# A transformer block on one core: another order of every engine's pieces, and the global attention added inside a TensorE accumulation

## The diff under test

The pieces of a pass are put in another order on TensorE, ScalarE, VectorE and GpSimd, and the bank uses are listed in the new order. The addition `og` and its use of bank Y0 are gone. In its place `out_turned` does two matmuls into one accumulation in Y1: the global part with its operands exchanged, so that it comes out turned, and `ol` against the identity. VectorE's division waits for the accumulation of two tiles earlier before it writes `ol` again. GpSimd's `add_bias` waits for the last residual addition of two sequences earlier. The diff adds two functions to the kernel, `whole` and `warm`, that no line of it calls; they are left out below.

```diff
@@ -77,9 +77,9 @@
 
 
 USES = {
-    "T": "e_xt b_nt a_xt g_gate b_lg g_loc g_gmt a_bias e_bias c_ot0 c_ot1 c_ot2 c_ot3 b_pgt b_vg".split(),
-    "Y0": "b_q b_v0 c_og0 a_exp0 c_wo0 c_og1 a_exp1 c_wo1 e_exp0 c_og2 a_exp2 c_wo2 e_exp1 c_og3 a_exp3 c_wo3 e_exp2 e_exp3".split(),
-    "Y1": "b_k b_v1 c_bt0 a_exp0 c_bt1 a_exp1 e_exp0 c_bt2 a_exp2 e_exp1 c_bt3 a_exp3 e_exp2 e_exp3".split(),
+    "T": "a_xt b_nt e_xt g_gate b_lg c_ot0 g_loc g_gmt a_bias e_bias c_ot1 c_ot2 c_ot3 b_pgt b_vg".split(),
+    "Y0": "b_q b_v0 a_exp0 e_exp0 e_exp1 c_wo0 a_exp1 c_wo1 a_exp2 c_wo2 a_exp3 c_wo3 e_exp2 e_exp3".split(),
+    "Y1": "b_k b_v1 c_bt0 a_exp0 e_exp0 e_exp1 c_bt1 a_exp1 c_bt2 a_exp2 c_bt3 a_exp3 e_exp2 e_exp3".split(),
     "O": "c_o0 c_o1 c_o2 c_o3 b_mt0 b_mt1".split(),
     "S0": "c_s0 c_s2 c_s4 c_s6 b_s0 b_s2 b_s4 b_s6".split(),
     "S1": "c_s1 c_s3 c_s5 c_s7 b_s1 b_s3 b_s5 b_s7".split(),
...
@@ -461,6 +464,8 @@
             def add_bias(r):
 
                 pb = r.buf("b")
+                if r.ran("b", 2):
+                    pool.wait_ge(read["Y0"], r.emptied("Y0", "c_wo3", 1))
                 pool.wait_ge(sems["x1_ready"], r.nth("x1_ready", TILES, "b"))
                 nc.gpsimd.tensor_tensor(x1b[pb][:, :, :], x1[pb][:, :, :], bout_s[:, :].unsqueeze(1).broadcast_to([P, TILES, P]), ALU.add)\
                     .then_inc(sems["x1b_ready"], 1)
...
@@ -503,27 +508,24 @@
 
             def body(r):
                 p, a, b, d, e = (s in r.stages for s in "pabde")
-                if b:
-                    add_bias(r)
                 if p:
                     rsqrt(r, 0, "p")
+                if b:
+                    add_bias(r)
+                if e:
+                    combine_all(r, "e", 0)
+                    combine_all(r, "e", 1)
+                if a:
+                    combine(r, 0)
+                    combine(r, 1)
+                    combine(r, 2)
+                    combine(r, 3)
+                    rsqrt(r, 1, "a")
                 if r.i == 0:
                     second_buffers()
-                if a:
-                    combine(r, 0)
-                    combine(r, 1)
-                if e:
-                    combine_all(r, "e", 0)
-                if a:
-                    combine(r, 2)
-                if e:
-                    combine_all(r, "e", 1)
-                if a:
-                    combine(r, 3)
                 if d:
                     rsqrt(r, 2, "d")
                 if a:
-                    rsqrt(r, 1, "a")
                     hold(r, 1, "a")
                 if e:
                     combine_all(r, "e", 2)
...
@@ -693,18 +704,15 @@
                     last = nc.tensor.transpose(T[:, j * P:(j + 1) * P], osb[t % 2][:, j * P:(j + 1) * P], ident)
                 last.then_inc(full["T"], 1)
 
-            def global_out(r, t):
-
-                pe.wait_ge(read["Y0"], r.claim("Y0", f"c_og{t}"))
+            def out_turned(r, t):
+
                 pb = r.buf("c")
-                nc.tensor.matmul(Y0[:, 0:P], pgt[pb][:, t * P:(t + 1) * P], vge[pb][:, :, :].rearrange("p h d -> p (h d)"), start=True,
-                                 stop=True, skip_group_check=True).then_inc(full["Y0"], 1)
-
-            def out_turned(r, t):
-
-                pe.wait_ge(read["Y0"], r.emptied("Y0", f"c_og{t}"))
+                pe.wait_ge(read["T"], r.emptied("T", f"c_ot{t}"))
                 pe.wait_ge(read["Y1"], r.claim("Y1", f"c_bt{t}"))
-                nc.tensor.transpose(Y1[:, 0:P], og[t % 2][:, :], ident).then_inc(full["Y1"], 1)
+                nc.tensor.matmul(Y1[:, 0:P], vge[pb][:, :, :].rearrange("p h d -> p (h d)"), pgt[pb][:, t * P:(t + 1) * P], start=True,
+                                 stop=False, skip_group_check=True)
+                nc.tensor.matmul(Y1[:, 0:P], ol[t % 2][:, :, :].rearrange("p h d -> p (h d)"), ident, start=False, stop=True,
+                                 skip_group_check=True).then_inc(full["Y1"], 1)
 
             def project(r, t):
 
...
@@ -717,117 +725,105 @@
                 g, a, b, c, e = (s in r.stages for s in "gabce")
                 if c:
                     logits(r, "c", 0)
+                if a:
+                    turn(r, 0, "a_xt", "a")
+                if c:
+                    logits(r, "c", 1)
+                if b:
+                    turn(r, 1, "b_nt", "b")
+                if c:
+                    logits(r, "c", 2)
                 if e:
                     turn(r, 2, "e_xt", "e")
-                if c:
-                    logits(r, "c", 1)
-                if b:
-                    turn(r, 1, "b_nt", "b")
-                if c:
-                    weigh(r, 0)
-                if a:
-                    turn(r, 0, "a_xt", "a")
                 if b:
                     q_k(r)
                 if g:
                     gate(r)
-                if c:
-                    logits(r, "c", 2)
                 if b:
                     values(r)
                 if c:
+                    weigh(r, 0)
                     weigh(r, 1)
+                if b:
+                    global_logits(r)
+                if c:
                     logits(r, "c", 3)
-                if b:
-                    global_logits(r)
-                if c:
+                    logits(r, "c", 4)
                     weigh(r, 2)
-                    logits(r, "c", 4)
+                    weighed_turned(r, 0)
+                    logits(r, "c", 5)
+                    weigh(r, 3)
                 if g:
                     locations(r)
                 if c:
-                    weigh(r, 3)
-                    logits(r, "c", 5)
+                    out_turned(r, 0)
+                    logits(r, "c", 6)
+                    weigh(r, 4)
                 if g:
                     gates_turned(r)
                 if c:
-                    weigh(r, 4)
+                    logits(r, "c", 7)
+                    weigh(r, 5)
                 if a:
                     bias(r, 0, "a")
-                if c:
-                    logits(r, "c", 6)
+                    experts(r, 0, "a", 0)
                 if e:
                     bias(r, 1, "e")
-                if c:
-                    weigh(r, 5)
-                    weighed_turned(r, 0)
-                    logits(r, "c", 7)
-                    global_out(r, 0)
-                    weigh(r, 6)
-                    out_turned(r, 0)
-                if a:
-                    experts(r, 0, "a", 0)
-                if c:
-                    weigh(r, 7)
+                if b:
+                    logits(r, "b", 0)
+                if e:
+                    experts(r, 1, "e", 0)
+                if c:
                     weighed_turned(r, 1)
-                    project(r, 0)
-                if b:
-                    logits(r, "b", 0)
-                if c:
-                    global_out(r, 1)
                 if b:
                     logits(r, "b", 1)
-                if c:
-                    out_turned(r, 1)
-                if a:
-                    experts(r, 0, "a", 1)
-                if c:
-                    weighed_turned(r, 2)
-                    project(r, 1)
-                if b:
                     logits(r, "b", 2)
                 if e:
-                    experts(r, 1, "e", 0)
+                    experts(r, 1, "e", 1)
+                if c:
+                    weigh(r, 6)
+                    weighed_turned(r, 2)
+                    weigh(r, 7)
+                    project(r, 0)
                 if b:
                     logits(r, "b", 3)
                 if c:
-                    global_out(r, 2)
+                    out_turned(r, 1)
+                if a:
+                    experts(r, 0, "a", 1)
+                if c:
+                    weighed_turned(r, 3)
                 if b:
                     logits(r, "b", 4)
                 if c:
+                    project(r, 1)
+                if b:
+                    maxima_turned(r, 0)
+                if c:
                     out_turned(r, 2)
                 if a:
                     experts(r, 0, "a", 2)
-                if c:
-                    weighed_turned(r, 3)
+                if b:
+                    global_turned(r)
+                    logits(r, "b", 5)
+                if c:
                     project(r, 2)
-                if b:
-                    logits(r, "b", 5)
-                if e:
-                    experts(r, 1, "e", 1)
-                if b:
-                    maxima_turned(r, 0)
+                    out_turned(r, 3)
+                if a:
+                    experts(r, 0, "a", 3)
+                if b:
                     logits(r, "b", 6)
                 if c:
-                    global_out(r, 3)
+                    project(r, 3)
                 if b:
                     logits(r, "b", 7)
-                if c:
-                    out_turned(r, 3)
-                if a:
-                    experts(r, 0, "a", 3)
-                if c:
```

(249 more changed lines are left out.)

29 lines of the change are left out of this document (10 added, 19 removed).

## The computation

```python
x = x + 0.5 * ffn(layernorm(x))
x = x + attn(layernorm(x))
x = x + 0.5 * ffn(layernorm(x))      # x: 8 sequences of 512 tokens of 128 channels

# ffn: eight experts, 128 x 128 each, one per token; an expert takes at most 512 tokens
probs = softmax(xt @ wg); idx = argmax(probs)
mask = one_hot(idx) * (cumsum(one_hot(idx)) - one_hot(idx) < C)
out = sum_e gate_e * (xt @ W[e].T + b[e])

# attn: 16 heads of 8 channels
attn_local  = softmax(q @ k.T * scale)   # a window of 64 keys about each query
attn_global = softmax(q @ kg.T * scale)  # kg, vg: every 64th token
out = (attn_local @ v + attn_global @ vg) @ w_out + b_out
```

## Where the time went without the edit

| what | value |
|---|---|
| time, median of 3 (us) | 496.01 |
| time of the profiled execution (us) | 496.61 |
| span of the profile (us) | 494.8 |
| TensorE (PE) matmul, busy | 369.1 us, 75% |
| TensorE weight load (PEld), busy | 245.0 us, 50% |
| VectorE (DVE), busy | 329.8 us, 67% |
| ScalarE (ACT), busy | 253.6 us, 51% |
| GpSimd (POOL), busy | 175.2 us, 35% |
| chain that ended last, by engine | DVE 36%, PE 33%, ACT 18%, issue 10%, POOL 2% |
| granted TensorE clock | 0.932 |

### Profiler output for the unedited kernel

How to read it: one execution, slowest core, us unless ns; L and a number is a source line. 1 busy time by engine, 2 the same in 40 slices (tenths; PEclk the granted TensorE clock), 3 DMA queues, 4 the chain that set the end, 5 groups by cost and what they waited for, 6 DMA issues and landing times.

```text
span 494.8 us, 11599 instructions
## 1 busy us (share of the span) xinstructions
PE 369.1 (75%) x4387; PEld 245.0 (50%) x4387; DVE 329.8 (67%) x1001; ACT 253.6 (51%) x600; POOL 175.2 (35%) x255
## 2 busy tenths in 40 slices
PE   0645665987688878887889888888888876768664
PEld 0213333754475546554755465556555556555221
DVE  5672687479667876688557946884578554973553
ACT  0232323752484578457744676558635872265323
POOL 3353024022402573246403760277016720230325
PEclk9995788899799999999969998999899997999979
DMA  5600871370044005400450018000900063000000
GB/s 165 163 0 0 158 183 22 107 84 1 4 130 60 2 3 133 77 1 5 117 92 1 1 37 154 1 3 3 185 3 1 4 134 55 1 21 8 1 21 22
DMA packets 26723, 26.75 MB, mean 54 GB/s; under 512 B 3884, under 2 KB 22380, under 8 KB 26668
## 3 DMA queue, kind: packets, MB, share of 16 engines
q1 hardware_dynamic: 26668, 26.01, 25.1%
HBM read 17.09 MB, written 8.91 MB: 53 GB/s over the span
## 4 chain that ended last, share of the span: by engine, by line
DVE 36%; PE 33%; ACT 18%; issue 10%; POOL 2%; DVEq 0%; POOLq 0%; ACTq 0%
ACT scaled L865 9%; DVE rmax L1216 6%; PE bank_O L684 4%; PE bank_T L589 4%; PE bank_Y L610 3%; PE bank_Y L601 3%; ACT pr L880 3%; PE bank_S L665 3%; DVE acc L1145 3%; PE bank_Y L603 2%; PE bank_Y L602 2%; PE bank_T L547 2%; PE bank_T L693 2%; DVE acc L1128 2%; DVE xt_lo L1075 2%
## 5 line engine op out<-in xcount | busy, mean ns | idle before, releaser
L865 ACT ACTIVATE scaled<-bank_Y,gms 128x128 f32<-128x128 f32 x336 | 93.6, 375 | 99.9 <-PE bank_Y L603 99.8
L665 PE MATMUL bank_S<-qx,ks 114*128 114x128 f16 (+1 forms) x1024 | 83.0, 227 | 12.4 <-DVE rmax L1216 9.4
L665 PEld LDWEIGHTS bank_S<-qx,ks 114*128 114x128 f16 (+1 forms) x1024 | 68.2, 102 | 27.5 <-DVE rmax L1216 11.8
L1216 DVE TRANSPOSE_TENSOR_REDUCE rmax<-bank_S 128x32 f32<-128x1024 f32 x64 | 77.7, 1233 | 0.0
L880 ACT ACTIVATE pr<-bank_S 128x1024 f32<-128x1024 f32 x64 | 65.4, 1023 | 17.1 <-PE bank_S L665 17.1
L601 PE MATMUL bank_Y<-we_hi,xt_lo 128*128 128x512 f16 x128 | 51.1, 399 | 18.1 <-DVE odd L1145 5.2
L471 POOL TENSOR_TENSOR twos<-scaled 128x256 f32<-128x256 f32 x32 | 23.3, 729 | 108.0 <-ACT scaled L865 108.0
L459 POOL TENSOR_TENSOR rstd<-ve,mhalf 128x4 f32<-128x4 f32 x24 | 24.5, 1021 | 101.8 <-DVE ve L1047 101.2
L684 PE MATMUL bank_O<-pr,va 128*9 128x64 f32 x2048 | 45.2, 232 | 16.5 <-ACT osb L933 9.6
L602 PE MATMUL bank_Y<-we_hi,xt_hi 128*128 128x512 f16 x128 | 50.9, 398 | 0.0
L603 PE MATMUL bank_Y<-we_lo,xt_hi 128*128 128x512 f16 x128 | 50.5, 394 | 0.0
(11 more groups left out here) (118 smaller groups left out, 700.1 us busy)
## 6 DMA issues: line engine op xcount, KB each, us to landing
ks<-k_parts SPq DMA_DIRECT2D x16, 384.0 KB, 7.9
k_parts<-k SPq DMA_DIRECT2D x8, 432.0 KB, 2.8
q_parts<-q SPq DMA_DIRECT2D x8, 384.0 KB, 2.4
qx<-q_parts SPq DMA_DIRECT2D x16, 192.0 KB
ks<-in_k_rows SPq DMA_DIRECT2D x2, 1056.0 KB
qx<-in_q_rows SPq DMA_DIRECT2D x2, 1056.0 KB
x<-in_x SPq DMA_DIRECT2D x8, 256.0 KB, 4.2
out<-y SPq DMA_DIRECT2D x8, 256.0 KB, 7.7
```

What stands on the lines that cost most here:

```text
L665: last = nc.tensor.matmul(bank[s][:, c * P:(c + 1) * P], ks[pb][0:rows, c, n % 2, (n // 2) * P:(n // 2 + 1) * P], qx[pb][0:rows, c, :, n * ...
L865: last = nc.scalar.activation(scaled[f][:, t % 2, slot, :], bank[n][:, (e - first) * P:(e - first + 1) * P], ACT.Copy, scale=gms[:, t, f, ...
L1216: nc.vector.tensor_reduce(rmax[:, n // 4, :, n % 4, :], bank[s][:, :].rearrange("p (h v q) -> p h v q", v=2, q=32), AX.X, ALU.max, apply_t ...
```

## Forecast, written ahead of the run

In-order queues handing over banks Y0 and Y1 set the pass, with no engine full. Terms of 1.2 and 1.5 us, 2.7 us a pass over eight passes, 21.6 us, took 496 to 474 us, range 454 to 495.

## On the chip

The edit saved 7.9% of the run time.

The kernel after took 457.61 us (median of 4 executions, 454.40 to 461.87), the kernel before beside it 496.81 us. The ratio is 0.921, with a 95% interval of 0.912 to 0.929: 7.9% faster. Ratios here leave out executions that a slower state of the chip disturbed, so they can differ a little from the ratio of two medians.

What follows compares the result with a forecast made beforehand.

Steps and rivals of the forecast that it cites:

- the two terms of the sum: Removing og, 1.2 us a pass, and an earlier nt at the pass boundary, about 1.5 us; together 2.7 us a pass.
- a remark on two tiles of the second ffn's experts: Two e tiles move from the crowded end of the pass into its middle, which may give more, down to 455 us.
- What bounds the pass: In-order queues handing banks Y0 and Y1 to each other; TensorE's some 8 us idle a pass is the most to gain.
- The term for og: VectorE's addition og, on the chain once a tile between two TensorE steps: removing it gains 1.2 us a pass.
- The term for the seam: At the pass boundary, nt behind one ScalarE exponential instead of two takes about 1.5 us off the chain.
- its strongest way to be slower: Logits and e's turn ahead of q and k products, two e scalings in a row: 1.5 us a pass, 508 us; slower 0.10.

## Looking back

### Why the prediction was right, and where it was not

The prediction was 474 us in a range of 454 to 495, with faster as the likeliest outcome. The time, 457.6 us, lies in the range. The gain, 39 us, is almost twice the 22 that its sum counted, and it came from another place: neither of the two terms of the sum was found as it was put. That the range held is in part luck, since for its lower end the prediction had no more than a remark on two tiles of the second ffn's experts.

**The main cause.** TensorE works through one queue in order, and the new order of the pieces on all engines lets it reach each piece when its operands are there. In a pass near the full clock its idle time fell from 8.70 to 4.66 us, and the pass from 50.83 to 46.35. The order without the fusion, with og put back, made the kernel 5.5% faster (474.5 us, ratio 0.945); the fusion without the order made it 1.6% slower (503.0 us, ratio 1.016). With the fusion in, the new order from the start of a pass to the first experts alone gave a ratio of 0.959, the new order from there on alone gave 0.966 once the first turn fitted it, and both together, which is the change, 0.921. Against the fusion alone these are 5.6%, 5.0% and 9.4%: the two halves nearly add up. All four engines were reordered together in each of these kernels; which engine's order matters most was not tested.

**What bounds the pass: in part right.** The prediction said that no engine was full, that in-order queues set the pass, and that TensorE's 8 us of idle time in a pass were the most a better order could give; some 4 of them were recovered. It named Y0 and Y1 as the banks that hold the queues up. That holds for the stretch from the first to the last product of the experts: there TensorE waited 3.1 us at these banks before and 0.5 us after. It misses the other half. In the stretch from the products for q to the first experts TensorE waited at bank O (1.14 us, for ScalarE's copy osb) and at bank T (0.50 us, for VectorE's lgs), which the prediction did not look at.

**The term for og, 1.2 us a pass: wrong as it was put.** The prediction took the four additions of 0.29 us off the pass because they stood on the chain of waits, once a tile. The chain holds two or three of the four of a full pass, 20 of 32 in all. Taking all four out of the old order gave nothing: the stretch of the experts went from 24.1 to 24.6 us. TensorE's waits for the attention output's matmuls stayed (0.78 us with og, 0.80 without), and waits of 0.47 us for VectorE's row maxima came in. In the new order, taking og out was worth about 2.6%, some 12 us in all, more than 1.2 us a pass. Four uses of Y0 went with it: with og put back, TensorE waited 1.9 us at Y0 and Y1 in the stretch of the experts, where in the kernel after it waited 0.5 us. (Where og stood in that kernel was a choice; a better place may make the difference smaller.) A piece on the chain is not a saving by its own length; what counts is who waits next. The prediction also had TensorE keep its instructions. In the trace the product with the identity has two records a tile, of 275 ns, where the turn had one, of 327 ns at the median. The Trainium skill, page "Perfetto Trace Analysis", section "Transposes", advises to turn with a transpose and not with a standard matmul. The trace agrees in so far as the matmul took more of TensorE's time, and the change gained in spite of it, since what it saved was a wait.

**The term for the seam, 1.5 us a pass: the step that failed.** Where one pass meets the next, the prediction put nt, ScalarE's copy of the turned tokens for q and k, behind one exponential in place of two and took the difference off the pass. ScalarE did leave the chain there, but the stretch from the last experts to the next product for q grew, from 5.6 to 6.6 us. The new order makes the layernorm for e (the second ffn's experts) the last piece of VectorE's pass, and TensorE now turns e last ahead of q, and waits for it. This is about the cost that the prediction named as its strongest way to be slower (e's turn ahead of the q and k products, put at 1.5 us; it stood ahead of them before too, but first). It came, at 1.0 us, and was paid many times over. Its place is no accident: with e turned first, as before, the new order of the later stretch cost 3.33 us in one wait and 9.9 us in this stretch, and the whole kernel took 505.7 us; the exchange of the two turns alone brought 485.5.

**What the sum left out.** The stretch from the products for q to the first experts, for which the prediction counted nothing, fell from 21.1 to 16.7 us. Of that 1.9 us are busy time of TensorE, 0.9 of it moved into the stretch of the experts; the waits in it, 2.9 us without gaps of issue, are gone. Putting one piece of VectorE's queue, `route`, ahead in the old order cut its first wait from 1.14 to 0.18 us but lengthened the next from 0.50 to 1.06, so this move alone does not give the gain. The prediction did allow for e tiles moved into the middle ("down to 455"): the stretch of the experts, with more work in it, fell from 24.1 to 23.0 us (to 23.5 in other passes).

**The clock.** Over the whole span the granted clock was 0.932 before and 0.917 after, so the kernel after is not faster by a higher clock. The five passes with all expert products gained 3.1, 4.5, 8.2, 5.4 and 5.4 us, 26.6 of the 42.2 us of the span; 9.8 us more lie ahead of them and 5.9 behind, where passes lack stages. The first two of before ran at a granted clock of 1.00, the other three at 0.91, 0.97 and 0.97; the passes of after, at 0.97 to 0.99, all took 45.9 to 46.4 us. So some of the gain in the last three lies in the clock: before paid for it (54.37 us at 0.91). Without their gaps of issue the two passes of before at 1.00 took 49.5 and 49.7 us and the two of after at 0.99 45.0 and 45.1: from these, some 4.5 us a pass, or 23 of the 26.6 us, is an estimate of what the order and the fusion gave without the clock. No run held the clock fixed, so it stays an estimate.

### What to carry to other kernels

Where several engines with fixed queues share banks, cut a pass into stretches and list, for each, the idle time of the engine that does most and what ended it; those waits, summed, are the most that an order can give. A piece that stands on the chain is worth its length only if nothing else is waited for right behind it: here four additions on VectorE, taken out alone, gave nothing. An order is a set: half of a good order can look worthless until the piece at its seam fits, so look at the stretches of the trace before a verdict on it. When a piece is made last on one engine, move what consumes it to the end of the consumer's queue as well; here that one exchange was worth some 20 us.

### What the runs showed of the hardware

TensorE's granted clock dropped for parts of long busy passes. In the pass of before that started at 235.39 us it was 0.80 over the stretch from the products for q to the first experts, a mix of the two levels of 2.4 and 1.2 GHz, after two passes at 1.00. TensorE was busy there for 20.96 of 24.28 us, against 17.11 of 21.10 us at 1.00 for the same instructions. The same stretch of after, from the products for q to the first experts, took 16.08 us at 0.93; at 1.00 it took 16.73 and 15.84 us, of which 1.36 and 0.84 were gaps of issue, so the lower clock cost about 0.7 to 1.1 us.

A single long wait can cost more than its length. In the kernel with the old order up to the first experts and the new order behind it, TensorE was idle for 3.33 us ahead of a turn. About a microsecond after it came back, the granted clock fell to 0.50, the level of 1.2 GHz, from 238.8 to 240.5 us. In the whole stretch from the last experts to the next product for q it was 0.83, with TensorE busy for 5.89 us. With the two turns exchanged, and no wait there over 1.6 us, TensorE was busy for 4.42 us with the same pieces, at 1.00. Over the five passes with all stages the clock in this stretch was 0.67 to 0.83 with the long wait and 0.85 to 1.00 without it.

TensorE also has gaps of up to 4.0 us now and then in which it waits for nothing that the profile shows (1.11 us in the second pass of before, 1.36 in that of after, 3.96 in one pass of the kernel with the turns exchanged). They don't fall into every pass, and a comparison of single passes has to take them out first. Those over 0.4 us add up to 7.6 us in the profile of before and 3.3 us in that of after; whether the order has a part in that stays open.
